# Masked-attention layer: transposes before scores, double-buffered rows, 32x96 scores and 64x64 contexts; logits in one pass in the last layers

### What does this kernel compute?

```python
# second layer, l = 0, 1
m_left  = einsum('bsh,oh->bso', h, W_left[l])
m_right = einsum('bsh,oh->bso', h, W_right[l])
u_left  = einsum('bih,bjh->bij', h, m_left) / temper
u_right = einsum('bih,bjh->bij', h, m_right) / temper
u = u_left * adj_tri + u_left * diag_mask + u_right * swapaxes(adj_tri, 1, 2)
delta_exp_u = exp(u) * adj
attention = delta_exp_u / (sum(delta_exp_u, axis=2, keepdims=True) + 1e-10)
h_lin = einsum('bsh,oh->bso', h, W_lin[l]) + b_lin[l]
h = relu(layer_norm(matmul(attention, h_lin)))
# third layer (the fourth is masked by adj instead)
a = einsum('bnhd,bmhd->bhnm', q, k) * SCALE + encoding_bias[:, None]
a = softmax(where(all(a == 0, -1)[..., None], -inf, a))
```

### Which lines change?

In the second layer the next slot's transposes come between the first two values and the scores, instead of after the last values. The transposed rows `hf` and their parts `hhi` and `hlo` have two buffers, and VectorE casts the high parts ahead of the masking of the scores. The scores have the rows as the stationary operand (32 columns) and both sides of the projections as the moving one (96 columns), in quarters of the partitions. The left and right weights are therefore not transposed on the host. The contexts are sixteen 64x64 products into four banks, without zero blocks. x has three buffers. The adjacency is loaded and its masks made for every slot, not once for two sub-layers. In the last layers one VectorE operation makes the logits of two tiles in a buffer `logits`; the exponential goes from there to `prob`.

```diff
-                values(n, w0 + 2, range(2, 4), lambda k: cbank[k % 2], free)
-                if not (last and s == 3):
-                    transposes(n + 1, 1 - a, s in (0, 3), i + (s == 3))
-                context(n)
+                projections(n, w0)
+                values(n, SLOT[w0 + 2], range(0, 2))
+                if not last:
+                    transposes(n + 1)
+                pair_scores(n)
+                values(n, SLOT[w0 + 2], range(2, 4))
+                context(n)
...
+            def pair_scores(n):
+                pe.wait_ge(cleared, 1)
                 pe.wait_ge(ml_evac, 2 * KC * (n + 1))
+                pe.wait_ge(mx_done, n)
+                for t in range(T):
+                    for c in range(KC):
+                        for b in range(2):
+                            for half in range(2):
+                                g, first = 2 * t + b, S * b + Q * half
+                                mm = nc.tensor.matmul(
+                                    scores[first:first + Q, t * P + Q * half:t * P + Q * half + 3 * Q],
+                                    hf[n % 2][:, c, g * S + Q * half:g * S + Q * half + Q],
+                                    sides[:, c, g, :, :, :].rearrange("p h w i -> p (h w i)")[:, Q * half:Q * half + 3 * Q],
+                                    start=(c == 0), stop=(c == KC - 1))
                 mm.then_inc(u_done, 1)
+
+            def context(n):
+                pe.wait_ge(d_done, n + 1)
+                for p in range(2):
+                    pe.wait_ge(v_evac, NROW * n + 3 + p)
+                    for y in range(2):
+                        for b in range(2):
+                            t, out = (2 * y + p, 2 * p + b) if n % 4 < 2 else (2 * p + y, 2 * b + p)
+                            rows = slice(S * b, S * b + S)
+                            mm = nc.tensor.matmul(context_banks[out][S * y:S * y + S, 0:DV], dt_[rows, t, :],
+                                                  val[rows, t, :], start=True, stop=True)
+                    mm.then_inc(c_done, 1)
...
+            for n in range(4 * iters):
+                i, s, l = n // 4, n % 4, n % 4 // 2
...
+                for m, g, a in done:
+                    final_sum(m, g, a)
+                    final_stats(g)
+                values_out(n, l, range(0, 2))
+                for m, g, a in done:
+                    final_apply(g, a)
+                if n + 1 < 4 * iters:
+                    high_parts(n + 1)
+                one_side(n)
+                values_out(n, l, [2])
+                deltas(n)
+                values_out(n, l, [3])
+                normalise(n)
+                apply(n)
...
-                for t in range(2):
-                    ins = nc.vector.scalar_tensor_tensor(
-                        prob[:, c, 2 * u + t, :, :], scores[:, :, 2 * u + t, :], scales[n // groups],
-                        adjp[n % 2][:, 2 * u + t:2 * u + t + 1, :].broadcast_to([P, HP, S]), ALU.mult, ALU.add)
-                ins.then_inc(s_evac, 1)
+                dve.wait_ge(exp_done, max(UNITS * (n - 1) + k + 1, 0))
+                row = logits[:, c, :, ts, :]
+                nc.vector.scalar_tensor_tensor(
+                    row.rearrange("p h t j -> p h (t j)"), scores[:, :, ts, :].rearrange("p h t j -> p h (t j)"),
+                    scales[n // groups], adjp[n % 2][:, ts, :].rearrange("p t j -> p (t j)").unsqueeze(1)
+                    .broadcast_to([P, HP, 2 * S]), ALU.mult, ALU.add).then_inc(s_evac, 1)
```

More of the change, by code:

```diff
@@ L22 @@
 PAIRS = H // 2
+Q = S // 2
 DEN = D
@@ L57 @@
     pass
[L60 to L68, removed]
 def split_weights(sh, eng, part, first, end):
@@ L87, in load_weights, with rows_pass, from_x, group @@
         sync.dma_start(sh.stage[k % 2][:, :, :], sh.w_dram[k]).then_inc(sh.w_in[k % 2], 16)
-def rows_pass(nc, sh, groups, layer, first_weight, x_in, x_out, adj_d, adjt_d, vec_d):
+def rows_pass(nc, sh, groups, first_weight, x_in, x_out, adj_d, adjt_d, vec_d):
     iters = groups // 2
[L98 to L102, removed]
-    scale = float(D) ** -0.5
-    weight_end = LOADED_BY[layer]
-    weight_from = 0 if layer == 0 else LOADED_BY[layer - 1]
-    at_start = 3 if soft else 0
+    nvec = 3
+    GAIN, SHIFT = 1, 2
+    NPROJ = NROW = 4
+    scale = float(D) ** -0.5
+    def from_x(n):
+        return n % 4 < 2
+    def group(n):
+        return 2 * (n // 4) + n % 2
+    def context_order(n):
+        return (0, 1, 2, 3) if n % 4 < 2 else (0, 2, 1, 3)
@@ L121, in sem @@
         def sem(name):
-            return ctx.enter_context(nc.semaphore(tag + name))
+            return ctx.enter_context(nc.semaphore("l1_" + name))
         vec = sb("vec", [P, 2, nvec, D])
-        x = [sb(f"x{a}", [P, T, D]) for a in "ab"]
+        x = [sb(f"x{a}", [P, T, D]) for a in "abc"]
         z = [sb(f"z{a}", [P, T, D]) for a in "ab"]
[L129 to L132, removed]
@@ L153, in rows_pass @@
-        small = sb("small", [P, 16, T])
+        hf = [sb(f"hf{a}", [P, KC, R]) for a in "ab"]
+        hhi = [sb(f"hhi{a}", [P, KC, R], F32R) for a in "ab"]
+        hlo = [sb(f"hlo{a}", [P, KC, R], F32R) for a in "ab"]
+        e = sb("e", [P, T, S])
+        dt_ = sb("dt", [P, T, S])
+        craw = sb("craw", [P, T, DV])
+        val = sb("val", [P, T, DV])
+        adjt = [sb(f"adjt{a}", [P, T, S]) for a in "ab"]
+        mask = [sb(f"mask{a}", [P, T, 2, 2, Q]) for a in "ab"]
+        adjn = [sb(f"adjn{a}", [P, T, S]) for a in "ab"]
@@ L157, in rows_pass, with value_bank @@
         faggr = sb("faggr", [P, T, 2])
[L158 to L164, removed]
+        ring = [ctx.enter_context(nc.psum_tensor(f"l1_ring{k}", [P, 512], F32)) for k in range(RING)]
+        scores = ctx.enter_context(nc.psum_tensor("l1_scores", [P, 512], F32))
+        cbank = [ctx.enter_context(nc.psum_tensor(f"l1_ctx{k}", [P, 512], F32)) for k in range(3)]
+        context_banks = (*cbank, ring[3])
+        def value_bank(n, k):
+            return cbank[2] if k == 3 and from_x(n) else cbank[k % 2]
+        DENS, REC, VAR, RSTD, AA, BB = (small[:, k, :] for k in range(6))
+        FV, FR, FB = (small[:, k, :] for k in range(6, 9))
         vec_in = [sem(f"vec_in{l}") for l in range(2)]
-        x_loaded = [sem(f"x_loaded{a}") for a in "ab"]
+        x_loaded = [sem(f"x_loaded{a}") for a in "abc"]
         adj_loaded = [sem(f"adj_loaded{a}") for a in "ab"]
@@ L208, in _, with load_x, load_adj @@
         def _(sync):
-            def load_x(a, g, half):
+            def load_x(g, half):
                 tiles = slice(T // 2 * half, T // 2 * (half + 1))
-                sync.dma_start(x[a][:, tiles, :], x_in[g][:, tiles, :]).then_inc(x_loaded[a], 16)
-            def load_adj(a, g):
+                sync.dma_start(x[g % 3][:, tiles, :], x_in[g][:, tiles, :]).then_inc(x_loaded[g % 3], 16)
+            def load_adj(n):
+                g, l, a = 2 * (n // 4) + n % 2, n % 4 // 2, n % 2
                 for b in range(2):
[L215 to L218, removed]
+                    for tile, src in ((adjt[a], adjt_d), (adjn[a], adj_d)):
+                        sync.dma_start(tile[S * b:S * b + S, :, :], src[l][b][g]).then_inc(adj_loaded[a], 16)
             def load_vectors(l):
@@ L224, in _, with store @@
             for half in range(2):
-                load_x(0, 0, half)
-            load_adj(0, 0)
-            load_weights(sh, sync, weight_from, weight_from + 2)
+                load_x(0, half)
+            load_adj(0)
+            load_weights(sh, sync, 9, 11)
             load_vectors(0)
-            load_weights(sh, sync, weight_from + 2, weight_from + at_start)
             for half in range(2):
-                load_x(1, 1, half)
-            load_adj(1, 1)
+                load_x(1, half)
+            load_adj(1)
             load_vectors(1)
[L234 to L249, removed]
+            load_weights(sh, sync, 11, 15)
+            for half in range(2):
+                load_x(2, half)
+            def store(g):
+                sync.wait_ge(y_done, g + 1)
+                sync.dma_start(x_out[g], z[g % 2][:, :, :]).then_inc(stored[g % 2], 16)
+            for n in range(4 * iters):
+                i, s = n // 4, n % 4
+                done = [2 * i] if s == 3 else [2 * i - 1] if s == 0 and i else []
+                for g in done:
+                    if g + 3 < groups:
+                        sync.wait_ge(x_half, g + 1)
+                        load_x(g + 3, 0)
+                        sync.wait_ge(x_used, g + 1)
+                        load_x(g + 3, 1)
+                    store(g)
+                if n + 2 < 4 * iters:
+                    sync.wait_ge(mask_done, n + 1)
+                    sync.wait_ge(d_done, n + 1)
+                    load_adj(n + 2)
+            store(groups - 1)
             for a in range(2):
@@ L254, in _, with transposes @@
         def _(pe):
-            def transposes(n, a, src_x, i, freed=None, first=0):
-                if src_x:
```

(193 more changed lines are left out.)

360 lines of the change are left out of this document (59 added, 301 removed).

### Where does the old version spend its time?

One profiled execution on the slowest core, in us unless ns is written; L12 is line 12 of the kernel. 1 busy time (PEld: TensorE's weight loads), 2 busy tenths in 40 slices (PEclk: granted clock), 3 DMA queues, 4 the chain that ended last, 5 costly groups with the idle time before them and its releaser, 6 DMA issues. The chain is left out here.

```text
span 2903.9 us, 59573 instructions
## 1 busy us (share of the span) xinstructions
PE 2755.8 (95%) x23360; PEld 2364.1 (81%) x23360; DVE 2116.9 (73%) x4962; ACT 1138.4 (39%) x2241; POOL 1379.8 (48%) x1255
## 2 busy tenths in 40 slices
PE   8999999999959999999999959999999999999997
PEld 7889988888848888888888847888888887888786
DVE  5788888888847775676576657787777876667766
ACT  2344344434423222322232214444444445554553
POOL 6755765675547555655565534222322223333333
PEclk9999999999979999999999989999999999999998
DMA  5011211121040110011011021011111111111111
GB/s 149 29 50 53 65 62 50 53 62 62 23 132 26 43 52 23 30 52 30 23 52 30 23 72 53 25 49 48 49 48 34 40 48 48 59 54 56 49 60 46
DMA packets 135015, 146.06 MB, mean 50 GB/s; under 512 B 57296, under 2 KB 132688, under 8 KB 134736
## 3 DMA queue, kind: packets, MB, share of 16 engines
q1 hardware_dynamic: 134736, 142.25, 16.1%
HBM read 91.89 MB, written 50.33 MB: 49 GB/s over the span
## 5 line engine op out<-in xcount | busy, mean ns | idle before, releaser
L1135 DVE TENSOR_TENSOR l_val<-l_ring,l_vec 64x384 f32<-64x384 f32 x512 | 284.5, 556 | 76.7 <-PE l_ring L950 69.9
L950 PE MATMUL l_ring<-whi,l_hhi 128*128 128x384 f32 x1152 | 272.9, 345 | 5.8 <-POOL wlo L79 5.8
L1467 PE MATMUL h_ring<-h_hhi,whi 128*128 128x512 f32 x576 | 243.5, 423 | 33.6 <-ACT h_q L1617 15.1
L1861 POOL TENSOR_TENSOR h_proba<-h_proba,h_mx 128x512 f32<-128x512 f32 x96 | 100.6, 1048 | 356.4 <-DVE h_mx L1720 356.4
L950 PE MATMUL l_ring<-wlo,l_hhi 128*128 128x384 f32 x1152 | 264.1, 337 | 0.0
L950 PE MATMUL l_ring<-whi,l_hlo 128*128 128x384 f32 x1152 | 264.0, 337 | 0.0
L1861 POOL TENSOR_TENSOR h_probb<-h_probb,h_mx 128x512 f32<-128x512 f32 x96 | 100.2, 1043 | 331.9 <-DVE h_mx L1720 331.9
L680 POOL TENSOR_TENSOR l_hlo<-l_hf,l_hhi 128x512 fp32r<-128x512 f32 x96 | 128.4, 1362 | 255.7 <-DVE l_hhi L477 255.7
L445 ACT ACTIVATE l_mt<-l_ring 128x512 f32<-128x512 f32 x192 | 114.9, 598 | 292.0 <-PE l_ring L345 292.0
L1467 PE MATMUL h_ring<-h_hhi,wlo 128*128 128x512 f32 x576 | 228.8, 397 | 0.0
L1467 PE MATMUL h_ring<-h_hlo,whi 128*128 128x512 f32 x576 | 227.9, 396 | 0.0
(11 more groups left out here) (221 smaller groups left out, 6734.4 us busy)
## 6 DMA issues: line engine op xcount, KB each, us to landing
l_hf<-xt SPq DMA_DIRECT2D x16, 864.0 KB, 5.5
l_x<-x SPq DMA_DIRECT2D x16, 768.0 KB, 4.5
h_xa<-x SPq DMA_DIRECT2D x32, 384.0 KB, 4.7
h_xb<-x SPq DMA_DIRECT2D x32, 384.0 KB, 5.1
x<-l_zfa SPq DMA_DIRECT2D x8, 768.0 KB, 3.5
x<-l_zfb SPq DMA_DIRECT2D x8, 768.0 KB, 4.2
l_xa<-x SPq DMA_DIRECT2D x16, 384.0 KB, 3.2
l_xb<-x SPq DMA_DIRECT2D x16, 384.0 KB, 3.2
```

The costliest lines, as they stand in the source:

```text
L950: mm = nc.tensor.matmul(ring[k % RING][:, 0:D], hh[:, c, first:first + P], ww[:, c, :], start=(j == 0), stop=(j == len(terms) - 1))
L1135: ins = nc.vector.tensor_tensor(val[half, (g + b) % GRAPHS, 0:D], ring[k % RING][half, 0:D], bias[half, :], ALU.add)
L1467: mm = nc.tensor.matmul(ring[k % 2][:, :], ww[:, c, m * P:(m + 1) * P], hh[:, c, :], start=(c == 0 and j == 0), stop=(c == KC - 1 and j == 2))
L1861: nc.gpsimd.tensor_tensor(row, row, mx[:, c, ts, :].rearrange("p t h -> p (t h)").unsqueeze(2) .broadcast_to([P, 2 * HP, S]), ALU.subtract ...
```

### What were the times without the change?

| | before |
|---|---|
| time, median of 3 runs | 2905.36 us |
| profiled execution: time, span | 2905.82 us, 2903.9 us |
| busy: TensorE, VectorE, GpSimd, ScalarE | 2755.8, 2116.9, 1379.8, 1138.4 us |
| TensorE busy between 830 and 1680 us (second layer) | 831.86 of 850 us |
| TensorE busy between 1680 and 2904 us (last layers) | 1134.4 of 1224 us |

### What happened to the run time?

Run time went down by 1.7%.

The changed kernel takes 2857.27 us (median of four runs, 2856.97 to 2857.74) against 2905.14 us: 0.9834 of the time before, 95% interval 0.9821 to 0.9848.

The account below looks back on a forecast made before the run. The prediction took TensorE to bound the second layer. About 16 slots gaining 0.6 us (10 us in all) and 3 us in the last layers gave 2905 - 10 - 3 = 2892 us, range 2872 to 2910.

Parts of the forecast that it names:

- they don't shrink: Second layer, contexts: their own arithmetic stays the same, as 64x64 quarters do four products at once; no saving.
- The scores were mis-sized: Second layer, scores: 96 columns in a quarter of the array save 0.75 us a slot or nothing; 0.3 us taken.
- The slots that finish a group: Second layer, half of all slots: casts put ahead make TensorE wait 0.5 to 1.5 us for the masked exponentials.
- this eats those slots' whole gain: Second layer: that wait leaves slots finishing a group no gain; about 16 others gain 0.6 us, 10 us in all.
- The waits that more banks and earlier transposes remove: Second layer, waits of the contexts: 0.3 us a slot is real and goes, about 10 us over 32 slots.
- The last layers: Last layers: one logits pass replaces two of 415 ns; VectorE saves about 0.1 us 192 times, worth 3 us.
- The third x buffer: Buffer for x: claimed to save nothing.

### Why was the prediction wrong?

It forecast faster, and the kernel became faster, but 2892 us was named with a range of 2872 to 2910, and 2857.27 us was measured: the gain is 48 us where 13 were forecast.

**Main cause: the contexts got half as long, and the prediction said they don't shrink.** Before, a slot multiplied four 128x128 matrices of which half were zero blocks; after, it multiplies eight 64x64 ones that hold no zeros, and four quarters of the array work at once. The prediction said that quarters do four products at once and that the work therefore stays; that holds for the sixteen products named ahead of it, but the code has eight. The trace shows 16 records a slot at two records for each product, hence eight, and 1.5 us from the first context to the next projection where it was 2.6. With the contexts alone put back to 128x128 the kernel took 2923.14 us, and with only the split masked product that this form needs 2883.30 us; the 39.8 us between them are TensorE's longer contexts, the largest single part of the gain. The Trainium skill, TensorEngine Tiling (Array Packing), in "Tiling Modes", says that the array can be run as four independent 64x64 tiles, and that different tiles load weights and multiply in parallel. By that rule eight quarter products take the place of two whole ones; the trace agrees in direction, with 1.59 us from the first record to the end of the last against 2.86 us for four whole ones on as many banks.

**A second part of the contexts was not priced: VectorE's masked product, one instruction instead of two.** Where VectorE is late it counts; where it is not, nothing changes. With the product alone put back to two halves the kernel took 2883.30 us, 26 us more, and its plain slots stayed as long. In the kernel before each half took 0.41 us, with GpSimd's low parts still to come; in the new order GpSimd works beside it, one product takes up to 0.95 us and two halves 2.32 us. So the new order would have cost dear with the old form; the change brought both together. With the order put back the single product took 0.42 us (median). The Trainium skill, SBUF — State Buffer, "Who interferes with whom", says that a VectorE instruction with two inputs in SBUF contends with a GpSimd instruction that reads SBUF. The lengthening from 0.42 to 0.93 us beside the low parts agrees.

**The scores were mis-sized.** They were taken to save 0.3 us a slot, from a guess between no gain, if issue holds the records at 31 ns, and 0.75 us. Issue did not hold them: records of 96 columns in a quarter of the array left 20.5 ns apart (96 in 1.97 us), and the scores ran 2.19 us in place of 3.02, 0.83 us less a slot. With 64x64 scores alone put back the kernel took 2871.48 us, 14.2 us more: the plain slots pay, and the slots that finish a group hide it in a wait that they have anyway.

**The slots that finish a group: the wait was right, the balance was not.** The prediction said that TensorE waits 0.5 to 1.5 us there for the masked exponentials, because the casts stand ahead of them. It waits 1.41 us in the slot shown, 27.4 us in 17 waits over the layer (6.3 us of it in two of the first slots), and with the casts moved behind in these slots alone 14 of the 17 waits vanish. But by the prediction this eats those slots' whole gain. TensorE's own work shrank by about 2 us instead of 0.6, so they still gained 0.84 us (26.46 to 25.62 us), and the plain slots 2.24 us (26.45 to 24.21 us). The wait can't simply be had back: with the casts later in these slots the kernel took 2863.71 us, 6.4 us more, as TensorE then waits for the next slot's parts.

**The first slots had no term.** Two of them took 30.79 and 28.14 us from scores to scores, before 26.56 and 26.45 us: GpSimd still makes low parts of weights there, the casts ahead of the masking took 6.73 us in one, and TensorE waited 3.9 us. That gives back 6 us of the gain.

**The waits that more banks and earlier transposes remove** were put at 0.3 us a slot. The stalls of 28.0 us behind the context copies are gone, but four whole-array contexts on four banks took 2.86 us against 3.06 us on two, so 0.2 us is what the banks gave. With the order of transposes and casts alone put back the kernel took 2866.46 us, so the new order is worth about 9 us, as a balance: it makes plain slots 1.2 us shorter, those that finish a group up to 0.4 us longer, and the two early ones 7.6 us longer together.

**The last layers** were put at 3 us. The traces show 7.3 us less in that stretch, and with its logits alone put back the kernel took 2860.57 us, 3.3 us more; the intervals overlap. That the effect is small was right. The third x buffer and the doubled adjacency loads weren't tried alone; TensorE's only wait for a load in the second layer is one of 32.5 us for x at its start, before and after alike.

**The parts don't add up.** Measured one at a time, contexts, scores, order and logits cost 39.8, 14.2, 9.2 and 3.3 us to put back, 66.5 us together, more than the 48 us gained. They act on each other through TensorE's waits for VectorE: in the second layer TensorE worked 64.6 us less and waited 23.4 us more.

### What carries over to other kernels?

Count the matmuls of a changed loop from its loops, and for each the share of the array and the columns it streams, before calling the arithmetic equal: a block-diagonal product on the whole array is half wasted, and quarter products in different quarters bring that half back. When a layer is bound by one engine on most slots and by another on some, price each edit for both kinds of slot; here shorter scores saved 0.83 us in one kind of slot, and in the other TensorE mostly waited that much longer. When work is moved earlier on one engine, look at what then runs beside its neighbours: the same VectorE product was more than twice as long beside GpSimd.

### What did the runs show of the hardware that was not expected?

Float32 records with 32 stationary and 96 moving columns left 20.5 ns apart, closer than the 30 ns of those with 64 and 64 (96 in 2.88 us). The masked product of VectorE on 64 partitions took from 0.42 to 1.39 us, the long ones beside GpSimd's low parts; the one on all 128 partitions took from 0.43 to 0.95 us in the changed kernel. Three casts of 128x512 took 6.73 us beside GpSimd's low parts of weights, and 1.10 us elsewhere in the same kernel.
